# Where the shift of a layer norm is folded into the feed-forward bias: third stage or last pair's pass

**Trace summary.** The page is one execution under the profiler, slowest core; times in us unless marked ns, Lnnn a source line. Parts: engine busy times, 40 slices in busy tenths (PEclk is TensorE's granted clock), DMA queues, the critical chain, the costliest instruction groups (busy, mean ns, idle before and its releaser), DMA issues. The chain is left out here.

```text
span 400.2 us, 15401 instructions; the slowest of 8 cores (394.2 to 400.2 us)
## 1 busy us (share of the span) xinstructions
PE 360.0 (90%) x6658; PEld 283.3 (71%) x6658; DVE 266.4 (67%) x575; ACT 166.6 (42%) x346; POOL 157.2 (39%) x229
## 2 busy tenths in 40 slices
PE   4969999999999999999999999989997789987895
PEld 4647878878779778779679678755855676556663
DVE  4367776985985976977977876543349563495633
ACT  4714335245244243353343234221433574545752
POOL 0638584293393683674565555002002100021020
PEclk9959999999999999999999999969899899998999
DMA  6600220011120131000000000000001010010100
GB/s 159 191 1 10 57 69 10 25 34 42 29 85 22 29 83 38 17 8 3 2 3 7 2 3 3 3 2 2 0 0 28 2 27 2 2 27 2 29 0 21
DMA packets 9591, 10.78 MB, mean 27 GB/s; under 512 B 1290, under 2 KB 7348, under 8 KB 9524
## 3 DMA queue, kind: packets, MB, share of 16 engines
q1 hardware_dynamic: 9524, 9.79, 9.2%
HBM read 8.53 MB, written 0.20 MB: 22 GB/s over the span
## 5 line engine op out<-in xcount | busy, mean ns | idle before, releaser
L479 PE MATMUL b_wk<-b_td,b_em 64*64 64x64 f32 x1280 | 46.7, 220 | 4.2 <-DVE b_em L1035 3.8
L860 ACT ACTIVATE b_ysb<-b_wk 128x512 f32<-128x512 f32 x40 | 23.9, 597 | 58.5 <-PE b_wk L479 58.4
L479 PEld LDWEIGHTS b_wk<-b_td,b_em 64*64 64x64 f32 x1280 | 41.6, 135 | 7.2 <-DVE b_em L1035 6.0
L1312 POOL TENSOR_TENSOR b_mt<-b_mt,b_em 128x192 f32<-128x192 f32 x48 | 40.1, 835 | 15.0 <-DVE b_em L1035 14.8
L462 PE MATMUL b_lv<-b_kq,b_kr 64*64 64x64 f32 x1536 | 37.1, 227 | 2.5 <-issue 1.9
L1326 POOL TENSOR_TENSOR b_kr<-b_kr,b_tot 128x256 f32<-128x256 f32 x40 | 26.9, 672 | 31.3 <-PE b_lv L462 31.3
L496 PE MATMUL b_wk<-b_ysb,b_tT 64*64 64x64 f32 x1024 | 38.2, 221 | 0.1
L2161 POOL TENSOR_TENSOR d_qx<-d_qx,d_qc 128x512 f32<-128x512 f32 x6 | 7.6, 1273 | 76.6 <-DVE d_qx L2005 76.6
L462 PEld LDWEIGHTS b_lv<-b_kq,b_kr 64*64 64x64 f32 x1536 | 30.5, 136 | 8.3 <-issue 5.0
L496 PEld LDWEIGHTS b_wk<-b_ysb,b_tT 64*64 64x64 f32 x1024 | 33.8, 134 | 2.1 <-ACT b_ysb L860 1.0
L1035 DVE TENSOR_TENSOR b_em<-b_lv,w_masks 128x512 f32<-128x512 f32 x48 | 32.5, 676 | 2.8 <-PE b_lv L462 2.6
(11 more groups left out here) (314 smaller groups left out, 847.9 us busy)
## 6 DMA issues: line engine op xcount, KB each, us to landing
w_wqkv<-in_wqkv_dram SPq DMA_DIRECT2D x6, 256.0 KB
d_vs<-d_vs SPq DMA_DIRECT2D x8, 130.0 KB, 2.4
w_ff<-in_ff_w_dram SPq DMA_DIRECT2D x3, 256.0 KB, 2.7
w_w<-in_w_dram SPq DMA_DIRECT2D x4, 170.5 KB
w_wv<-in_v_w_dram SPq DMA_DIRECT2D x1, 512.0 KB, 6.8
w_wo<-in_out_w_dram SPq DMA_DIRECT2D x1, 512.0 KB, 11.3
w_awo<-in_wo_dram SPq DMA_DIRECT2D x2, 256.0 KB
w_wqka<-in_k_w_dram SPq DMA_DIRECT2D x1, 448.0 KB, 6.7
```

The lines of the kernel that those rows point to most:

```text
L479: mm = nc.tensor.matmul(wk[r, h, cols(c)], em[r, e_slot(l, h), cols(c)], td[b % 2][r, h, cols(c)], start=True, stop=True)
L860: nc.scalar.activation(ysb[:, :, :], wk[:, :, 0:TC], ACT.Copy).then_inc(y_copy.sem, 1)
L1312: nc.gpsimd.tensor_tensor(v, v, halves(em, (e_slot(l, 0) + 1) * TC + Q, n, True, TC - Q, [2 * TC, 2]), ALU.add).then_inc(mt_up.sem, 1)
```

**Timings so far.**

| | us |
|---|---|
| three runs | 401.66, 400.38, 410.86 |
| median | 401.66 |
| the profiled execution's own time | 401.98 |
| its span, slowest core (core 4) | 400.2 |
| spans of all cores | 394.2 to 400.2 |
| busy, of the span: PE / DVE / ACT / POOL | 360.0 / 266.4 / 166.6 / 157.2 |
| mean granted TensorE clock, core 4 | 0.964 |

**Task.**

```python
h = (h - mu) / jnp.sqrt(var + 1e-05) * lg + lb
h = h @ w1 + b1
a, g = jnp.split(h, 2, axis=-1)
h = a * jax.nn.gelu(g, approximate=False)
x = x + h @ w2 + b2
```

**Modification.** The 12 products move into the last pair's pass. The six of layer 0 go into the first gap, where the filler shrinks from 512 columns to 256; the six of layer 1 take the place of the second filler. Their results lie in the PSUM bank `pj`; ScalarE copies them to a new SBUF tile `fold` with two activations, and the gate's product, which shares the bank, waits for these. In stage C one filler of 256 columns stands where the products were, and VectorE adds `b1` to `fold`. The counts of the two shared semaphores go up by one.

```diff
+            def fold_shift(layer):
+
+                lw = wts["layers"][layer]
+                for half in range(2):
+                    for m in range(3):
+                        at = layer * 6 + half * 3 + m
+                        mm = nc.tensor.matmul(pj[0:HM[m], at:at + 1], lw["w1"][:, half, m * P:m * P + HM[m]], lw["lb"][:, 0:1],
+                                              start=True, stop=True)
+                return mm
...
                     pe.wait_ge(acc_done.sem, acc_done.at(0, LP - 2))
-                    keep_busy(pj, T)
+                    pe.wait_ge(wts["d_in"], 16 * wts["d_loads"])
+                    keep_busy(pj, T // 2)
+                    fold_shift(0)
                 if b:
                     chain_s(b, 0)
                 level(b, 1)
...
                 if more:
                     prep_k(b + 1)
                 else:
-                    keep_busy(pj, T)
+                    fold_shift(1).then_inc(gate_mm, 1)
                 if b:
                     chain_u(b, 1)
...
                 else:
+                    pe.wait_ge(gate_done, 1)
                     nc.tensor.matmul(gate_bank, u2_w[:, :], g1, start=True, stop=True).then_inc(gate_mm, 1)
...
-                    pe.wait_ge(gate_done, 1)
+                    pe.wait_ge(gate_done, 2)
                     keep_busy(pj, T)
...
                 if more:
                     copy_k(b + 1)
+                else:
+                    act.wait_ge(gate_mm, 1)
+                    nc.scalar.activation(view(keep["fold"], 0, [[3, 4], [1, 2]]), view(pj, 0, [[3, 4], [1, 2]]), ACT.Copy)
+                    nc.scalar.activation(view(keep["fold"], 2, [[3, 4], [1, 1]], HM[2]), view(pj, 2, [[3, 4], [1, 1]], HM[2]),
+                                         ACT.Copy).then_inc(gate_done, 1)
                 copy_y(b, 1)
...
-                    act.wait_ge(gate_mm, 1)
+                    act.wait_ge(gate_mm, 2)
                     nc.scalar.activation(gateT[:, 0, :], gate_bank, ACT.Sigmoid, bias=u2_b[:, :]).then_inc(gate_done, 1)
...
-            dve.wait_ge(gate_done, 1)
+            dve.wait_ge(gate_done, 2)
             take_o(HP, 0)
...
         pe.wait_ge(wts["d_in"], 16 * wts["d_loads"])
-        for layer, lw in enumerate(wts["layers"]):
-            for half in range(2):
-                for m in range(3):
-                    at = layer * 6 + half * 3 + m
-                    mm = nc.tensor.matmul(pb[0:HM[m], 6, at:at + 1], lw["w1"][:, half, m * P:m * P + HM[m]], lw["lb"][:, 0:1],
-                                          start=True, stop=True)
-        mm.then_inc(folded_mm, 1)
+        keep_busy(256)
         pe.wait_ge(sq_ms.sem, 1)
...
-            if i == 2:
-                pe.wait_ge(folded, 4)
...
-        dve.wait_ge(folded_mm, 1)
         for layer, lw in enumerate(wts["layers"]):
             for r, m, n in ((slice(0, P), 0, 2), (slice(0, HM[2]), 2, 1)):
-                nc.vector.tensor_tensor(b1n[r, layer, :, m:m + n], view(pb, 6 * 512 + layer * 6 + m, [[3, 2], [1, n]], r.stop),
+                nc.vector.tensor_tensor(b1n[r, layer, :, m:m + n], view(keep["fold"], layer * 6 + m, [[3, 2], [1, n]], r.stop),
                                         lw["b1"][r, :, m:m + n], ALU.add).then_inc(folded, 1)
```

More of the change, by code:

```diff
@@ L1468, in spread, with stage_c @@
     return mm
-def stage_c(nc, ctx, keep, wts, pb, room, centre, early, hs, shifted, factors, b1n, folded, folded_mm):
+def stage_c(nc, ctx, keep, wts, pb, room, centre, early, hs, shifted, factors, b1n, folded):
     sig = lambda n, per=1: Signal(ctx, nc, "c_" + n, per)
@@ L1633, in stage_d @@
         SD_LN, R_LN = 4 * NCF, 5 * NCF
-        folded, folded_mm = (ctx.enter_context(nc.semaphore("d_" + n)) for n in ("folded", "folded_mm"))
+        folded = ctx.enter_context(nc.semaphore("d_folded"))
         gl = sb("gl", [P, 3, TF]); hm = sb("hm", [P, 3, TF + 2]); xo = sb("xo", [P, TF + 1]); yo = sb("yo", [P, TF])
@@ L1680, in weights @@
             return [wts["layers"][layer][k] for k in names]
-        run_c = stage_c(nc, ctx, keep, wts, pb, (ex, on, pT, sq), centre, early, hs, shifted, factors, b1n, folded, folded_mm)
+        run_c = stage_c(nc, ctx, keep, wts, pb, (ex, on, pT, sq), centre, early, hs, shifted, factors, b1n, folded)
         with nc.Block() as block:
@@ L2230, in build @@
                     acc=sb("acc", [P, B, T]), beta=sb("beta", [P, B, NC, H]),
-                    ln_eps=sb("ln_eps", [P, 1]), rms_eps=sb("rms_eps", [P, 1]))
+                    ln_eps=sb("ln_eps", [P, 1]), fold=sb("fold", [P, 6 * LAYERS]), rms_eps=sb("rms_eps", [P, 1]))
         with nc.Block() as block:
```

**Effect.** The edit saved 0.54% of the run time.

The changed kernel takes 400.26 us (median of 19 runs, 398.54 to 407.08); the kernel before, also in 19 runs, takes 402.25 us. The ratio, taken from the runs that a lower clock on one die had not slowed, is 0.9946, with a 95% interval from 0.9931 to 0.9962: about 2.2 us less. The profiled execution has a span of 396.9 us on its slowest core, core 5 (before: 400.2 us on core 4); the eight spans go from 392.7 to 396.9 us (before: 394.2 to 400.2).

What follows compares the result with a forecast made beforehand. The prediction took TensorE's order to bound the first lines of stage C. From 401.0 us, 1.83 gained less 0.70 lost, about 1.1 us, gave 399.9 us, range 398.0 to 402.0.

Steps and rivals of the forecast that it cites:

- The products stand in front of the sums: Start of stage C: the sums wait behind one-column instructions; starting at 276.49 in place of 278.32 gains 1.83 us.
- The clock in stage C: Stage C without the one-column products may keep full clock, worth up to 0.84 us between 280 and 282 us.
- The first gap's 0.70 us: Last pair's pass: the gap grows from 1.12 to 1.82 us ahead of the state product, a loss fully on the path.
- The second gap's 0.13 us: Last pair's pass: the gap grows from 1.13 to 1.26 us before a product that waits for VectorE anyway; none counted.
- ScalarE's two copies: ScalarE's two small copies were claimed to fall into idle time.
- The strongest way to a slower kernel: Last pass: one-column products bring the clock's fall, some 4 us at 0.58, costing about 1.7 us; net 0.6 us slower, 401.6.

**Why the prediction came close, and which steps of it failed.**

The main cause of the gain is that stage C got rid of the twelve one-column products at its start, and it gained twice by that: 1.89 us in the mean over the cores because the norm's sums no longer stand behind them, and another 1.90 us because the granted TensorE clock no longer falls behind them. The last pair's pass takes back 1.18 us, nearly all of it by the same fall of the clock, now in the pass. Together that makes 2.61 us in the mean core; the slowest core, which the metric takes, gained about 2.2 us (ratio 0.9946, 0.9931 to 0.9962). The prediction had 1.1 us, from 401.0 to 399.9; measured were 400.26 us beside 402.25. That 399.9 lies within 0.4 us of 400.26 is in good part luck: the start, the mean of two runs, was 1.25 us under the later median of the kernel before, and the gain was put some 1 us too small; the two errors cancel.

- **The products stand in front of the sums, 1.83 us are gained: held.** Measured were 1.89: the sums start 0.67 us after the stage's first line, before 2.56. With the pass left as it was and the products made nowhere, stage C took the same 16.31 to 16.33 us on six of eight cores, so its gain needs nothing of the pass.
- **The clock in stage C is worth up to 0.84 us and stays out of the sum: this term was mis-sized.** It is worth 1.1 to 2.8 us by core, 1.90 in the mean. The 0.84 was read from one stretch of 2 us (280 to 282) on one core, where the clock stood at 0.58. On that core it stood at 0.56 for the next 2 us as well, and on another at 0.50 for over 6 us. With fillers of 512, 512 and 128 columns in place of the products, the clock stayed at 1.00 on all eight cores, and stage C took 17.82 us in place of 19.31 to 21.00, though its sums started only 0.38 us earlier (2.18 us after the first line in place of 2.56). That the twelve one-column products, with their weight loads, are what lets the clock fall here is shown by this run, and by the one with fillers in the pass, below. A few such products did not: the six of the norm's sums stand in stage C of every kernel here (0.73 us), and in the changed kernel the clock stays at 1.00 behind them.
- **The first gap's 0.70 us lies on the path in full: this step failed.** The gap did grow, by 0.66 us, but on the two cores whose clock held the pass grew by 0.07. VectorE did wait longer for the state product behind the gap (on core 5 1.49 us, before 0.83 on core 4), but the instruction behind that wait became shorter by 0.58 us. These are the rows of the kernel before on core 7, the pass of pair 6 and then the last pass (timeline; POOL is GpSimd):

```profile
198.23 0.70 DVE L1055 TENSOR_TENSOR b_tT<-b_ident,b_em 128x512 f32<-128x512 f32 x1
198.34 1.27 POOL L1345 TENSOR_TENSOR b_ysq<-b_yt 128x384 f32<-128x384 f32 x1
...
227.44 0.82 POOL L1345 TENSOR_TENSOR b_ysq<-b_yt 128x384 f32<-128x384 f32 x1
227.54 1.26 DVE L1055 TENSOR_TENSOR b_tT<-b_ident,b_em 128x512 f32<-128x512 f32 x1
```

  Whichever of the two starts second takes about half a microsecond more. In the last pass GpSimd's square was first, and VectorE's subtraction took 1.26 us. And these are the same two in the changed kernel, core 7:

```profile
227.94 0.82 POOL L1363 TENSOR_TENSOR b_ysq<-b_yt 128x384 f32<-128x384 f32 x1
...
228.70 0.68 DVE L1073 TENSOR_TENSOR b_tT<-b_ident,b_em 128x512 f32<-128x512 f32 x1
```

  The longer gap lets VectorE come when the square is all but done, so it waits for TensorE during the time for which it would have been held up anyway. With full-column fillers in the pass, so that the clock held, a gap longer by 0.60 us made the pass no longer; a further 0.42 us then cost 0.63. The reserve was 0.6 us, and the change used it up. The Trainium skill (SBUF — State Buffer, Who interferes with whom) says that a VectorE instruction with two SBUF inputs contends with a GpSimd instruction that reads SBUF, and that issue order decides which of them blocks; the trace agrees, with 1.26 and 0.82 us in one order and 0.70 and 1.27 in the other.
- **The second gap's 0.13 us is not counted: held.** The two gaps together cost 0.07 us where the clock held. ScalarE's two copies, 0.18 and 0.17 us, fell into idle time, as forecast.
- **The strongest way to a slower kernel, that the one-column products bring the clock's fall into the pass: it came, on six of eight cores, and did not decide.** It cost these cores 1.0 to 2.4 us beyond the 0.07 (forecast: about 1.7), 1.1 in the mean over all eight. It didn't turn the sum, because stage C got back more than was counted. With fillers in place of the products, of the same duration within 0.06 us, the clock held at 1.00 on every core of two runs, and the pass took 27.9 us everywhere: the longer gap did not make the clock fall, the one-column products did. With the changed pass and the old stage C together, both falls stood in one run, and the kernel came out slower than before, if barely clear of noise (1.0025, 1.0001 to 1.0048, both with a low clock in stage D).

The Trainium skill (TensorE: Matmul & The Clock Gate, What's actually happening) says of the array's clock that "the default state is throttled, and activity releases the throttle". The traces agree that the clock follows what the engine does, and show that being occupied is not enough: occupied with the one-column products, its clock fell from 1.00 to 0.50, while it stayed at 1.00 behind wide matmuls of like duration. So the sum came out near half of the measured gain: two terms of opposite sign were left out, the clock of stage C (1.90 us in place of nothing) and the clock of the pass (1.11 us), and one was put in that isn't there, the 0.70 us of the first gap (0.07).

What stays open: why two of the eight cores kept their clock in the pass with the same instructions; what the whole kernel would gain with stage C's part alone, for lack of comparable runs of the kernel before; why, in the sessions of the experiments, the mean clock lay under 0.95 on 180 of 240 cores of the kernels with the twelve products in stage C and on 52 of 176 of those without; and how the difference of the slowest cores splits up, since the clock also falls elsewhere on single cores. In the profiled run of the kernel before, core 4, the slowest, lost 2.4 us to a fall between the pass and stage C that its neighbours didn't have. Such a fall, with no one-column product in that stretch, stood on 10 of the 48 cores of the six traces without products in the pass, and on none of the 16 cores of the two with them. Whether the changed kernel wins back part of its pass there is not shown: each trace is one execution.

**What to carry to other kernels.**

A row of one-column products can occupy TensorE like real work and still let its clock fall, so its price is its own time plus what the next microseconds lose at half clock: for the twelve products of this kernel 1.9 us and 1.9 us. Moving such products under cover moved the second price along with them on six of eight cores, so look for a place where the work behind them does not depend on TensorE's speed, or keep wide matmuls between them (neither was tried here). And before a longer gap on one engine is called "on the path", read the instruction behind the wait: if it is slow because another engine blocks it, the gap may only fill that time.

**What the runs showed of the hardware that was not expected.**

The fall of the clock is a matter of single cores: with the same instructions, the pass took 27.96 us on two cores and up to 30.41 on another, and stage C of the kernel before took 19.31 to 21.00 us. With wide fillers in the pass the spread of both is gone (27.89 to 27.91 and 16.31 to 16.32 us on 16 cores), though not that of the stretch between them (19.6 us on ten, 22.0 on six). And one pair of instructions on VectorE and GpSimd changed its durations from 0.70 and 1.27 us to 1.26 and 0.82 with a start order that differed by some 0.2 us.
